# Cross-attention and expert layer on one core: an order of its own for every step, and scores on 64 rows

## The edit

- The hardware loop is gone; the first step, the middle steps and the last step each have a list of their own on every engine, and the rings' orders follow (`R_FIRST`, `R_STEP`, `R_LAST`, likewise for the other rings). The last step now holds the experts of batch 3 too, interleaved with those of batch 2.
- Start: context and key weights are loaded ahead of the query weights, and keys are multiplied before the queries, in two halves, as the context is cleaned in two halves. ScalarE rounds the query weights (it was VectorE), GpSimd makes half of their rests. Values are made in the first step, and the output weights are split in it, their rests on GpSimd. The value and output weights are loaded into the places of batches 2 and 3, which are loaded later.
- Scores: a pair of heads takes only its 64 rows of keys and queries; two pairs, in the two halves of the rows, are multiplied alternately into neighbouring banks. ScalarE then takes the exponentials of both banks in one instruction, and VectorE clips both in one.
- The matmul that adds the output bias has 128 rows, filled up with zeros, where it had 33.
- Experts' output: ScalarE copies it out of PSUM and GpSimd adds it to x (batches 0 to 2); VectorE did both in one. ScalarE copies the correction part of the experts' first product; GpSimd does the small operations on variances. The value blocks are not copied for each step any more.

```diff
-    ring_r = Ring(4, R_STEP, R_BEFORE, apart="S", last=R_LAST)
+    ring_r = Ring(4, {BEFORE: R_BEFORE, 0: R_FIRST, 1: R_STEP, 2: R_STEP, 3: R_LAST}, apart="SU")
...
             sp.dma_start(xs[:, 2:NT, :], x_tiles[:, 2:NT, :]).then_inc(x0b_in, 16)
-            sp.dma_start(wq_raw[:, :, :], wide(wq_t)).then_inc(wq_in, 16)
             sp.dma_start(ctx_sb[:, :, :], wide(ctx_t)).then_inc(ctx_in, 16)
             sp.dma_start(wk[:, :, :], wide(wk_t)).then_inc(wk_in, 16)
-            sp.dma_start(xs[:, NT:2 * NT, :], x_tiles[:, NT:2 * NT, :]).then_inc(x1_in, 16)
-            sp.wait_ge(t_full, NT)
-            sp.dma_start(wv[:, :, :], wide(wv_t)).then_inc(wv_in, 16)
-            sp.wait_ge(ctx_ok, 1)
+            sp.dma_start(wq_raw[:, :, :], wide(wq_t)).then_inc(wq_in, 16)
+            sp.dma_start(wv_raw[:, :, :], wide(wv_t)).then_inc(wv_in, 16)
             sp.dma_start(wo_raw[:, :, :], wide(wo_t)).then_inc(wo_in, 16)
...
-            def scores(b, p):
-                k = take(ring_r, b, f"S{p}")
-                c, i = p // 2, p % 2
-                passes(ps_r[k][:, :],
-                       three(kbd[:, c, i, :], kbd[:, KC + c, i, :], q_hi[:, c, :], q_lo[:, c, :])).then_inc(s_full, 1)
+            def scores(b, c):
+
+                uses = [f"S{2 * c + i}" for i in range(2)]
+                out = [ps_r[take(b, use)] for use in uses]
+                for which, (k_part, q_part) in enumerate(((c, q_hi), (c, q_lo), (KC + c, q_hi))):
+                    for i in range(2):
+                        r = slice(2 * HD * i, 2 * HD * (i + 1))
+                        mmi = pe.matmul(out[i][:, :], kbd[r, k_part, :], q_part[r, c, :],
+                                        start=which == 0, stop=which == 2)
+                        if which == 2:
+                            mmi.then_inc(s_full, 1)
...
-            def exp_scores(b, p):
-                act.wait_ge(s_full, NP * b + p + 1)
-                act.activation(probs[:, p, :], ps_r[ring_r.bank(b, f"S{p}")][:, :], ACT.Exp, scale=SCALE
-                               ).then_inc(exp_ok, 1)
+            def exp_scores(b, c):
+
+                k = ring_r.bank(b, f"S{2 * c}")
+                act.wait_ge(s_full, NP * b + 2 * c + 2)
+                act.activation(probs[:, 2 * c:2 * c + 2, :],
+                               ps_r4[:, 512 * k:512 * (k + 2)].rearrange("p (c n) -> p c n", c=2), ACT.Exp, scale=SCALE
+                               ).then_inc(exp_ok, 2)
...
-        ones_k = sb("ones_k", [33, P], F32R)
+        ones_k = sb("ones_k", [P, P], F32R)
...
-        bo_hl = sb("bo_hl", [33, H], F32R)
+        bo_hl = sb("bo_hl", [P, H], F32R)
...
+            def take_up(part, bb, t):
+                act.wait_ge(u_full, ring_r.count(part, f"U{t}"))
+                if bb:
+                    act.wait_ge(out_ok, NT * (bb - 1) + t + 1)
+                act.copy(up_out[:, t, :], ps_r[ring_r.bank(part, f"U{t}")][:, :]).then_inc(u_free, 1)
...
+            def add_up(bb, t):
+
+                pool.wait_ge(u_free, NT * bb + t + 1)
+                xt = xs[:, NT * bb + t, :]
+                pool.tensor_tensor(xt, up_out[:, t, :], xt, ALU.add).then_inc(out_ok, 1)
```

TensorE's list for the start, before and after:

```diff
             pe.wait_ge(ident_ok, 1)
-            for t in range(NT):
-                hs_transpose(BEFORE, 0, t)
+            hs_transpose(BEFORE, 0, 0)
+            hs_transpose(BEFORE, 0, 1)
+            pe.wait_ge(wk_in, 16)
+            pe.wait_ge(ctx_ok, 1)
+            keys(0)
+            hs_transpose(BEFORE, 0, 2)
+            hs_transpose(BEFORE, 0, 3)
+            pe.wait_ge(ctx_ok, 2)
+            keys(1)
             pe.wait_ge(wq_hi_ok, KC)
             pe.wait_ge(wq_lo_ok, KC)
             for m in range(2):
                 query(BEFORE, m)
-            pe.wait_ge(ctx_ok, 1)
-            pe.wait_ge(wk_in, 16)
-            for m in range(KC):
-                keys(m)
-            pe.wait_ge(wv_in, 16)
-            for j in range(2):
-                values(j)
-            pe.wait_ge(wo_hi_ok, KC)
-            pe.wait_ge(wo_lo_ok, KC)
-            pe.wait_ge(bo_step, 3)
-            pe.wait_ge(ones_ok, 1)
-            step(0, experts=False)
+            first_step(0)
```

TensorE's list for the end (VectorE, ScalarE and GpSimd have theirs to match):

```diff
-                project(b, 2)
-                project(b, 3)
-                if not ahead:
-                    up(b, 2)
-                    up(b, 3)
...
-            x1n_transpose(AFTER, B - 1, 0)
-            x1n_transpose(AFTER, B - 1, 1)
-            down(AFTER, 0)
-            x1n_transpose(AFTER, B - 1, 2)
-            x1n_transpose(AFTER, B - 1, 3)
-            down(AFTER, 1)
-            hid_transpose(AFTER, B - 1, 0)
-            up(AFTER, 0)
-            up(AFTER, 1)
-            hid_transpose(AFTER, B - 1, 1)
-            up(AFTER, 2)
-            up(AFTER, 3)
...
+                project(b, 2)
+                up(b, 0)
+                att_transpose(b, 3)
+                up(b, 1)
+                x1n_transpose(AFTER, b, 0)
+                hid_transpose(b, b - 1, 1)
+                project(b, 3)
+                x1n_transpose(AFTER, b, 1)
+                down(AFTER, (0,))
+                up(b, 2)
+                down(AFTER, (1,))
+                x1n_transpose(AFTER, b, 2)
+                up(b, 3)
+                x1n_transpose(AFTER, b, 3)
+                down(AFTER, (2,))
+                hid_transpose(AFTER, b, 0)
+                down(AFTER, (3,))
+                up(AFTER, 0)
+                up(AFTER, 1)
+                hid_transpose(AFTER, b, 1)
+                up(AFTER, 2)
+                up(AFTER, 3)
```

More of the change, by code:

```diff
@@ L68, with __init__ @@
 class Ring:
-    def __init__(self, banks, order, before=(), apart="", last=()):
+    def __init__(self, banks, parts, apart=""):
         self.banks = banks
         self.apart = apart
[L78 to L85, removed]
@@ L87, in bank @@
-    def bank(self, part, use):
[L88 to L92, removed]
-    def count(self, part, use):
[L96 to L107, removed]
-    def freed(self, part, use):
[L111 to L116, removed]
+        self.all = [(part + u.count("+"), u.strip("+")) for part in sorted(parts) for u in parts[part]]
@@ L393, in scores, with keys @@
-            def scores(b, p):
-                k = take(ring_r, b, f"S{p}")
-                c, i = p // 2, p % 2
-                passes(ps_r[k][:, :],
-                       three(kbd[:, c, i, :], kbd[:, KC + c, i, :], q_hi[:, c, :], q_lo[:, c, :])).then_inc(s_full, 1)
+            def keys(half):
+                for m in range(KC):
+                    bank = ps_r[ring_r.bank(BEFORE, f"K{m}")]
+                    chunks_in = (2 * half, 2 * half + 1)
+                    mmi = passes(bank[:, 0:B * T],
+                                 [(wk[:, c, m * P:(m + 1) * P], ctx_clean[:, c, :]) for c in chunks_in],
+                                 start=half == 0, stop=half == 1)
+                    if half == 1:
+                        mmi.then_inc(mm_full, 1)
@@ L466, in step @@
                 scores(b, 3)
+                hs_transpose(b, b + 1, 0)
+                hs_transpose(b, b + 1, 1)
+                pe.wait_ge(mm_free, ring_r.count(0, "V1"))
+                weigh(b, 0, 0)
+                weigh(b, 0, 1)
+                hs_transpose(b, b + 1, 2)
+                hs_transpose(b, b + 1, 3)
+                weigh(b, 1, 0)
+                weigh(b, 1, 1)
+                query(b, 0)
+                weigh(b, 2, 0)
+                att_transpose(b, 0)
+                att_transpose(b, 1)
@@ new lines, in first_step, with step @@
+                weigh(b, 2, 1)
+                pe.wait_ge(wo_hi_ok, KC)
+                pe.wait_ge(wo_lo_ok, KC)
+                pe.wait_ge(bo_step, 3)
+                pe.wait_ge(ones_ok, 1)
+                project(b, 0)
+                weigh(b, 3, 0)
+                att_transpose(b, 2)
+                weigh(b, 3, 1)
+                project(b, 1)
+                query(b, 1)
+                att_transpose(b, 3)
+                project(b, 2)
+                project(b, 3)
+            def step(b):
+                pe.wait_ge(mm_free, ring_r.count(b - 1, "Q1"))
+                x1n_transpose(b, b - 1, 0)
+                pe.wait_ge(kbd_ok, 4 * (b + 1))
+                pe.wait_ge(mm_free, ring_r.count(b - 1, "Q0"))
+                scores(b, 0)
+                x1n_transpose(b, b - 1, 1)
+                scores(b, 1)
@@ L647, in step @@
+                att_hi(b, 1)
+                att_hi(b, 2)
+                query_hi(b, 1)
+                att_hi(b, 3)
+                x1_norm(b, 0)
+                x1_norm(b, 1)
+            def step(b):
+                x1_hi(b, 0)
+                exp_scores(b, 0)
+                x1_hi(b, 1)
+                hs_norm(b + 1, 0)
+                exp_scores(b, 1)
+                hs_norm(b + 1, 1)
                 query_hi(b, 2)
                 query_hi(b, 3)
-                if ahead:
-                    hs_norm(b + 1, 0)
-                    hs_norm(b + 1, 1)
@@ new lines, in wo_high @@
+            def wo_high(c):
```

(59 more changed lines are left out.)

907 lines of the change are left out of this document (548 added, 359 removed).

## The program it belongs to

```python
h = layernorm(x)
q, k, v = h @ Wq.T + bq, nan_clean(ctx) @ Wk.T + bk, nan_clean(ctx) @ Wv.T + bv   # by head
s = clip(where(mask, clip(q @ k.T / sqrt(32), -50, 50), -10000), -50, 50)
p = softmax(s); p = p / (p.sum(-1) + 1e-8)
delta = clip(rs, 0, 0.3) * ((p @ v) @ Wo.T + bo)
x = x + (delta - mean) / sqrt(var + 1e-5) * gamma + beta
h = layernorm(x)
w = softmax(h @ router.T); gate = w * (one of the two largest of 8)
x = x + sum_e gate_e * (silu(h @ down_e.T) @ up_e.T)
```

## The kernel as it stood

| what | us |
|---|---|
| median of 3 runs | 270.91 (263.46 to 273.95) |
| span of the profiled execution | 270.2 |
| PE busy | 236.5 (88%), 1184 matmuls |
| DVE busy | 199.3 (74%) |
| ACT busy | 103.0 (38%) |
| POOL busy | 58.0 (21%) |
| chain that ended last | PE 55%, DVE 28%, DMA 5%, issue 4%, ACT 4% |
| PE busy in 20 to 42, 42 to 62, 62 to 85 us | 21.09, 18.11, 22.60 |
| granted PE clock in 200 to 240 us | 0.79 |

### Profiler output for the unedited kernel

One profiled execution on the slowest core, in us unless ns is written; L12 is line 12 of the kernel. 1 busy time (PEld: TensorE's weight loads), 2 busy tenths in 40 slices (PEclk: granted clock), 3 DMA queues, 4 the chain that ended last, 5 costly groups with the idle time before them and its releaser, 6 DMA issues.

```text
span 270.2 us, 3828 instructions
## 1 busy us (share of the span) xinstructions
PE 236.5 (88%) x1184; PEld 190.6 (71%) x1184; DVE 199.3 (74%) x522; ACT 103.0 (38%) x184; POOL 58.0 (21%) x100
## 2 busy tenths in 40 slices
PE   0239989979999999999999999999999899997283
PEld 0227846778776889888678888976788788875171
DVE  3597799263798798848988798399786461899954
ACT  2510365470502638651325596221536110204410
POOL 3800705024030320701020252010320000103200
PEclk9999999995999999999999999999999557999869
DMA  6939960000000000000030000004000000020204
GB/s 231 364 111 261 327 225 2 0 1 2 0 0 0 2 1 1 2 0 0 13 146 0 0 0 0 0 0 155 1 0 0 2 0 0 0 81 0 78 0 155
DMA packets 9298, 14.62 MB, mean 54 GB/s; under 512 B 1602, under 2 KB 2626, under 8 KB 9284
## 3 DMA queue, kind: packets, MB, share of 16 engines
q1 hardware_dynamic: 8256, 13.65, 14.4%
q10 hardware_dynamic: 1028, 0.80, 1.3%
HBM read 10.25 MB, written 4.19 MB: 53 GB/s over the span
## 4 chain that ended last, share of the span: by engine, by line
PE 55%; DVE 28%; DMA 5%; issue 4%; ACT 4%; ACTq 2%; SPq 0%; POOL 0%; DVEq 0%
PE ps_r L346 34%; PE ps_v L406 8%; PE ps_t L363 7%; PE ps_v L437 4%; DMA stage<-wq_t 3%; DVE ln_st L761 3%; DVE d_st L854 2%; DVE wv L863 2%; DVE attt_lo L775 2%; DVE xs L938 2%; DMA bv_bc<-bv 2%; DVE wq_hi L1026 1%; DVE wk L836 1%; DVE vbd_all L813 1%; PE ps_v L440 1%
## 5 line engine op out<-in xcount | busy, mean ns | idle before, releaser
L406 PE MATMUL ps_v<-dr_raw,stage 128*128 128x66 f32 x256 | 36.0, 300 | 2.9 <-ACT dr_raw L635 1.5
L406 PEld LDWEIGHTS ps_v<-dr_raw,stage 128*128 128x128 f32 x256 | 35.1, 218 | 3.9 <-ACT dr_raw L635 1.8
L346 PE MATMUL ps_r<-hst_hi,wq_hi 128*128 128x512 f32 x64 | 27.4, 428 | 1.5 <-DVE hst_lo L775 1.5
L566 ACT CAST attt_hi<-ps_t 128x512 fp32r<-128x512 f32 x32 | 17.7, 588 | 28.2 <-PE ps_t L363 27.7
L346 PE MATMUL ps_r<-wo_hi,attt_hi 128*128 128x512 f32 x64 | 27.9, 436 | 0.0
L1117 POOL TENSOR_TENSOR xs<-xs,beta_bc 128x512 f32<-128x512 f32 (+1 forms) x16 | 20.1, 1287 | 32.5 <-ACT wv L579 18.5
L590 ACT ACTIVATE q_hi<-ps_r,bq_sb 128x512 fp32r<-128x512 f32 x16 | 11.0, 688 | 41.4 <-PE ps_r L346 33.0
L346 PE MATMUL ps_r<-hst_lo,wq_hi 128*128 128x512 f32 x64 | 26.6, 416 | 0.0
L346 PE MATMUL ps_r<-hst_hi,wq_lo 128*128 128x512 f32 x64 | 26.4, 413 | 0.0
L346 PE MATMUL ps_r<-wo_lo,attt_hi 128*128 128x512 f32 x64 | 26.1, 408 | 0.0
L346 PE MATMUL ps_r<-wo_hi,attt_lo 128*128 128x512 f32 x64 | 26.0, 406 | 0.0
(11 more groups left out here) (115 smaller groups left out, 474.2 us busy)
## 6 DMA issues: line engine op xcount, KB each, us to landing
out<-xs SPq DMA_DIRECT2D x16, 256.0 KB, 2.1
xs<-x SPq DMA_DIRECT2D x1, 2048.0 KB, 12.7
xs<-x SPq DMA_DIRECT2D x2, 512.0 KB, 3.8
stage<-wq_t SPq DMA_DIRECT2D x1, 1024.0 KB, 8.7
wk<-wk_t SPq DMA_DIRECT2D x1, 1024.0 KB, 11.8
xs<-x SPq DMA_DIRECT2D x1, 1024.0 KB, 13.7
wv<-wv_t SPq DMA_DIRECT2D x1, 1024.0 KB, 5.4
stage<-wo_t SPq DMA_DIRECT2D x1, 1024.0 KB, 7.3
```

The lines of the kernel that those rows point to most:

```text
L346: last = pe.matmul(dst, w, m, start=start and i == 0, stop=stop and i == n - 1)
L406: mmi = pe.matmul(ps_v[k][:, i * VW:(i + 1) * VW], probs[:, p, t * P:(t + 1) * P], vbd[:, p, :], start=True, stop=True)
L566: act.copy(dst, ps_t[ring_t.bank(part, use)][:, 0:c * P].rearrange("p (c n) -> p c n", c=c)).then_inc(done, 1)
```

## Expected

TensorE was taken to bound the middle, latency the ends. The terms -18.0 - 1.7 + 1.6 - 5 - 4 + 2 = -25 led from 271 to about 246 us, range 233 to 258.

## On the chip

The kernel now needs 8.5% less time.

The kernel after took 242.9 us (median of 4 runs, 241.59 to 243.31), the kernel before 272.4 us (263.46 to 274.41). The ratio is 0.915 with a 95% interval of 0.904 to 0.927: faster. The kernel before comes with a high and with a low granted clock; the ratio takes its executions with the high one, so it leaves out a part of the 29.5 us between the two medians.

A forecast was written before the change was run, and what follows sets the result against it.

The forecast's parts named there:

- That TensorE bounds the middle: Middle, 85 to 135 us: TensorE busy 49.67 of 50 us, VectorE 40.44, so only TensorE work removed pays there.
- Scores on 64 rows: Score matmuls: key blocks take their 64 real rows; if neighbours overlap, half of 23.4 + 12.5 us goes, -18.0 us.
- going in and out: Around the half-height score matmuls: entering and leaving them costs an estimated 0.1 us, 16 times, +1.6 us.
- The bias on 128 rows: Bias matmul: 515 ns on 33 rows against about 406 for full ones; sixteen on 128 rows save 1.7 us.
- Keys into the idle start: Start: keys' matmuls (7.1 us) go ahead of the queries while query weights land, which now queue later; -5 us.
- The interleaved end: Last step: its tail is interleaved tile by tile, taking a third of the 12 us of idle, -4 us.
- New waits: VectorE's work given to ScalarE and GpSimd: keeps VectorE from becoming the limit, but new waits there cost +2 us.

## Looking back

### Why the prediction was right and what in it was wrong

The time, 242.9 us, lies in the forecast range of 233 to 258 us around 246, and the direction was right. The sum was right by errors that cancel, which is luck: its largest term was several times too large, the start was half of what it gave, the end's gain came another way, and a share of the gain that is the granted clock was not in it.

**The main cause.** The gain of 29.5 us is mostly the start, then the last step and the granted clock, not the cheaper scores. With the old start put back alone (query weights and queries ahead of the keys) the kernel took 251.9 us, 10.0 us longer than a kernel beside it that differed from the new one only in the order of the six score matmuls of a group (241.9 us). With the last step's old orders put back alone it took 255.7 and 256.9 us, 12.8 and 14.0 us longer than the new kernel; 4 to 8 us of that are lost clock, by an estimate from the clocks of the executions. With the score matmuls alone put back on 128 rows it took 248.7 us, 5.8 longer. That these add up to some 29 us is no proof that they are independent. A comparison at equal clock says the same of the start: the old kernel with its scores on 64 rows and the new kernel each have a profiled execution that lost 3.4 us of clock, of 258.4 and 239.9 us. Of the 18.5 us between them the start is 12.7 (first score at 42.9 and 27.9 us, less 2.3 us by which the first step, now with the values, is longer), the two middle steps 3.0 and the last step 2.8.

**That TensorE bounds the middle, so that its work there is time.** In the records it did: 50.87 busy of 51.2 us in a middle step. But it did not follow that every us taken off it shortens the step. With the scores alone on 64 rows in the old kernel, a middle step lost 1.2 us of TensorE time and 0.5 us of length; the rest became idle time, most of it waits for VectorE, which is 80% busy there.

**Scores on 64 rows: -18.0 us, and +1.6 for going in and out.** This is the term that failed, by size; the overlap itself is real. The prediction took half of the busy time, at 406 ns for a matmul. Matmuls are pipelined: the next one starts 0.23 us behind, so 96 cost 22 us of time and not 36. A group of six went from 1.38 to 0.89 us inside and lost about 0.1 us on each side: some 0.3 us for each of 16 groups, 5 us of TensorE. Measured as time: 2.9 us when done alone in the old kernel (at equal clock), 5.8 us when undone alone in the new one (up to 1.7 of it clock). Perfetto Trace Analysis in the Trainium skill, section Identifying the Most-Contended Engine, says that matmul busy share is no good measure of how close TensorE is to its peak, since its pipelined instructions look smaller in the trace. The trace agrees that recorded lengths mislead, though here they look longer: 0.39 us recorded and 0.23 us from start to start.

**The bias on 128 rows: -1.7 us.** Read only in the traces: from the start of the bias matmul to that of the second one behind it took 0.76 us (83.84 to 84.60) and takes 0.55 now (196.00 to 196.55), some 3.4 us for 16, an estimate from one place in each. It was not run by itself.

**Keys into the idle start: -5 us.** Right in kind, half in size: 10.0 us with the old start put back alone. The matmuls were counted (7 us), but not the chain behind them: with the keys last, their rounding and the copy into blocks stand bare ahead of the first score, and TensorE waited 3.7 us for the copy. Nor was the speed: with the old start the first twelve query matmuls were 0.43 us apart, with the keys' matmuls ahead of them 0.23, some 2.4 us.

**The interleaved end: -4 us, a third of the idle time.** The mechanism did not show as forecast. TensorE's idle time in the last step did not fall (14.0 us before, 15.0 after); what fell from the old kernel to the new was busy time, by 11.6 us, at a granted clock of 0.95 in place of 0.85. In two executions with the same mean clock in the last step, the old kernel with its scores on 64 rows took 69.7 us for it and the new kernel 66.9. Within the new kernel the old orders have 19.8 us idle, so the new ones do take idle time out there; that they only make up for what ScalarE's and GpSimd's new work put in fits these figures, but was not tested, and a part of the 4.8 us goes with the low clock.

**New waits: +2 us.** Right: in the two middle steps TensorE is idle for 3.3 of 98.1 us, where it was for 0.7 of 102.2.

**The granted clock was not in the sum.** The table of the kernel before had it (0.79 from 200 to 240 us), and the prediction took it as given. A line through 27 executions of the kernel before says that it lost 8 to 10 us to the clock, the new kernel some 2. That the orders of the last step bear on it, is shown by the runs with that step's old orders in the new kernel: all eight executions lost 12 to 23 us of clock, the new kernel's 3 to 6. In the old kernel the same orders came with more or less of it, 5 to 21 us lost. A short wait can have a slow stretch behind it: in a run of the kernel before with one wait more in each step the clock was at half for some 3.4 us behind 2.2 us without work. But that kernel, at 277.8 us, lost no more clock over its whole length than the kernel before; the 6.4 us more are about its three pauses. Which of the gaps in the last step made it fall stays open; no single one was closed alone. The parts of the change that gave VectorE's work to ScalarE and GpSimd, and the loop that was unrolled, were not undone by themselves either.

### What to carry to other kernels

Price a TensorE saving by the distance from start to start of its matmuls, not by their busy time, and subtract what going in and out of another row layout costs; then look whether the next engine is near enough to turn the rest into a wait. Where a product's result goes through rounding and a copy before it is used, put it first and its longer neighbour behind it: the neighbour hides the whole chain. In a stretch with a granted clock below 1, look at TensorE's short waits just ahead of the fall and try to fill them with other matmuls; here orders that do so went with 6 us of lost clock in place of 17, but no single wait was closed alone.

### What the runs showed of the hardware

- Matmuls on the upper and on the lower 64 rows ran in pairs with the same start, whether they were issued alternately or three and three: 0.89 and 0.90 us for the six, 241.9 us for the kernel with the second order.
- A matmul on 64 rows or on 33 made its neighbours start about 0.1 us late (0.32 to 0.34 us in place of 0.23 from start to start; 0.42 behind one on 33 rows).
- Six matmuls on full rows took 1.38 us behind another full matmul, whether they alternate between two banks (85.47 to 86.85 in the kernel after, put back to 128 rows) or three go to one bank and three to the next (90.57 to 91.95 in the kernel before). Behind transposes they took 1.46 to 1.48 us in either order (92.74 to 94.20 in the kernel before).
- After 2.2 us without work TensorE ran some 3.4 us at 1.2 GHz, behind each of the three pauses of one run; behind blocks of matmuls of 66 columns with waits of 1.0 and 0.6 us between them it ran some 16 us so.
- At the start of the span the row of the granted clock read 1.00 while full matmuls started 0.43 us apart (20.75 to 25.0 us in the kernel before); later ones started 0.23 us apart.
